# Sums by source kept in PSUM, nodes by features, through the whole stage

## The chip, the core and the metric

One NeuronCore of a Trainium2 chip runs one program. The metric is the device time of one execution in microseconds, as a median over runs. Five engines work beside each other and meet at semaphores: PE (TensorE, matrix products into PSUM), DVE (VectorE), ACT (ScalarE), POOL (GpSimd) and SP (SyncE, which here issues DMA). A product on PE has two operands: one is loaded into the array first (a LDWEIGHTS row, engine PEld in the profile), the other is streamed past it column by column (a MATMUL row). PE's clock is granted by the chip at one of two levels, 1.2 or 2.4 GHz; the profile shows it as 0.50 or 1.00.

## What is computed

A graph network of four layers over 6250 nodes and 106250 edges: SchNet-like filter convolution, GCN, edge attention and GINE, each behind a layer norm and with a residual. The change lies in the first layer's sum of messages over the source node:

```python
h = x @ w_in + b_in
Wij = ssp(f_ij @ w_f1 + b_f1) @ w_f2 + b_f2
Wij = Wij * rcut_ij[:, None]
x_ij = h[idx_j] * Wij
agg = jax.ops.segment_sum(x_ij, idx_i, num_segments=n_atoms)
out = ssp(agg @ w_o1 + b_o1) @ w_o2 + b_o2
```

`x_ij` has 64 features (F0) an edge, and `idx_i` is the edge's source.

## The kernel before

An earlier stage has sorted the edges by source and scattered their rows into a table in HBM (`Dr.by_src0`). A row ends in the 64 features of `x_ij`, the source's number and the target's. Nodes come in 49 blocks of 128 (NB), and the sorted table in 880 tiles of 128 rows; a block starts on a tile of its own, so every tile belongs to one block, and a table `K.srt_blk` says to which. Eight tiles make a group (G), so there are 110 groups (NG2). The stage is `sum_by_source`.

For each group, with four buffers (L) in turn:

- SP loads the rows of the eight tiles (L973, 264 KB), once PE has summed the group four before, and POOL has noted its numbers.
- POOL subtracts the tile's first node number from the source numbers (L997) and copies source and target (L998, L999).
- DVE compares the relative numbers with 0..127 (L1042): eight one-hot tiles of 128 edges by 128 nodes, fp32, in `hot`.
- ACT casts them to bytes (L1014) and issues their store (L1016); a later layer reads them.
- PE zeroes half of the PSUM tile `p_sum` with two products of a row of zeros (L1079), and then makes eight fp32 products (L1081), each in two passes. The tile's 64 features are the loaded operand, the one-hot tile is streamed, and the result, 64 features by 128 nodes, is added in PSUM to one of eight slots. The slot is the tile's block less the group's first block; its numbers are read into PE's registers (L68, `K.srt_slot`).
- DVE adds the eight slots to eight blocks of the accumulator `K.acc` in SBUF (L1051), 64 x 1024, from the group's first block on.

On DVE the comparison of group g + 2 stands behind the addition of group g, so that two groups are ahead of the additions. Before the first group DVE clears the whole of `K.acc` (L1031). PE waits for the comparison, and for the addition that frees the PSUM half.

Behind the stage, a barrier of all engines; then `sorted_row`, which starts with 14 transposes on PE (L1107), and `nodes_after_filter`, which reads `K.acc` as features by nodes. In the first stages of the kernel `nodes_before_filter` has products that the prediction compares with: L551 transposes 128 x 128, and L560 makes `x @ w_in`, with the nodes' 128 x 128 tile loaded and the 64 columns of `w_in` streamed, fp32.

Of the kernel before, what the change touches and what calls it, by code (L numbers as in the profile page):

```python
# [35 lines left out]
NB = -(-N // P)  # L36
NR = NB * P
NW = NR + P
G = 8
# [8 lines left out]
NG2 = T2 // G  # L48
# [4 lines left out]
F0 = 64  # L53
# [904 lines left out]
def sum_by_source(nc, K, Dr, s):  # L958

    L = 4  # L960
    rows = s.sb("rows", [P, L, G, XR - XM])
    hot, hot8 = s.sb("hot", [P, L, G, P]), s.sb("hot8", [P, L, G, P], U8)
    none16 = s.sb("none16", [1, 512], BF16)
    p_sum = s.ps("p_sum", [F0, 2, G, P])
    landed = [s.sem(f"landed{q}") for q in range(L)]
    stored = [s.sem(f"stored{q}") for q in range(L)]
    hot_ready, summed, added, tick, noted, cleared, rel_ready, packed = (
        s.sem(n) for n in ("hot", "summed", "added", "tick", "noted", "cleared", "rel", "packed"))
    with nc.Block() as block:
        @block.sync  # L970
        def _(sp):
            def load(g, q):
                nc.sync.dma_start(rows[:, q], Dr.by_src0[bass.ds(g * GE, GE), XM:XR].rearrange("(j p) f -> p j f", p=P)).then_inc(landed[q], 16)  # L973

            for q in range(L):
                load(q, q)
            def again(g, q):

                sp.wait_ge(summed, g - L + 1)
                nc.sync.sem_inc(tick, 1)  # L980
                sp.wait_ge(noted, g - L + 1)
                nc.sync.sem_inc(tick, 1)
                load(g, q)

            with nc.sync.Fori(1, NG2 // L) as i:
                for q in range(L):
                    again(i * L + q, q)
            for q in range(NG2 % L):
                again(NG2 // L * L + q, q)

        @block.gpsimd
        def _(pool):
            def note(g, q, loads):

                pool.wait_ge(landed[q], loads * 16)
                pool.sem_inc(tick, 1)
                nc.gpsimd.tensor_tensor(out=K.srt_rel[:, bass.ds(g * G, G)], in0=rows[:, q, :, F0], in1=K.base[:, bass.ds(g * G, G)], op=ALU.subtract).then_inc(rel_ready, 1)  # L997
                nc.gpsimd.tensor_copy(K.srt_f[:, bass.ds(g * G, G)], rows[:, q, :, F0])  # L998
                nc.gpsimd.tensor_copy(K.srt_dst[:, bass.ds(g * G, G)], rows[:, q, :, F0 + 1]).then_inc(noted, 1)  # L999

            with nc.gpsimd.Fori(0, NG2 // L) as i:
                for q in range(L):
                    note(i * L + q, q, i + 1)
            for q in range(NG2 % L):
                note(NG2 // L * L + q, q, NG2 // L + 1)

        @block.scalar
        def _(act):
            def keep(g, q, loads):

                act.wait_ge(hot_ready, g + 1)
                act.wait_ge(stored[q], loads * 16)
                act.sem_inc(tick, 1)
                nc.scalar.copy(hot8[:, q].rearrange("p j n -> p (j n)"), hot[:, q].rearrange("p j n -> p (j n)")).then_inc(packed, 1)  # L1014
                act.wait_ge(packed, g + L + 1)
                nc.scalar.dma_start(Dr.hots[bass.ds(g * P, P), :], hot8[:, q].rearrange("p j n -> p (j n)")).then_inc(stored[q], 16)  # L1016

            for q in range(L):
                act.sem_inc(stored[q], 16)
            with nc.scalar.Fori(0, NG2 // L) as i:  # L1020
                for q in range(L):
                    keep(i * L + q, q, i + 1)
            for q in range(NG2 % L):
                keep(NG2 // L * L + q, q, NG2 // L + 1)
            for q in range(L):
                act.wait_ge(stored[q], (NG2 - q + L - 1) // L * 16 + 16)

        @block.vector
        def _(dve):
            nc.vector.memset(none16[:], 0.0).then_inc(cleared, 1)  # L1030
            nc.vector.memset(K.acc[:], 0.0).then_inc(cleared, 1)  # L1031
            nc.vector.memset(K.srt_f[:, T2:TP], -1.0)
            nc.vector.memset(K.srt_rel[:, T2:TP], -1.0)
            dve.wait_ge(cleared, 2)

            def hots(g, q):

                rel = K.srt_rel[:, bass.ds(g * G, G)]
                dve.wait_ge(rel_ready, g + 1)
                dve.wait_ge(packed, g + 1)  # L1040
                dve.sem_inc(tick, 1)
                nc.vector.tensor_tensor(out=hot[:, q], in0=K.lane[:].unsqueeze(1).broadcast_to([P, G, P]),  # L1042
                                        in1=rel.unsqueeze(2).broadcast_to([P, G, P]), op=ALU.is_equal).then_inc(hot_ready, 1)

            def add(g, q):

                first = load_values(nc, DVE, K.srt_blk[0:1, bass.ds(g * G, 1)], NB)
                dve.wait_ge(summed, g + 1)
                dve.wait_ge(added, g + 2)
                window = K.acc[0:F0, bass.ds(first[0] * P, G * P)]  # L1050
                nc.vector.tensor_tensor(out=window, in0=window, in1=p_sum[:, q % 2].rearrange("p j n -> p (j n)"), op=ALU.add).then_inc(added, 1)  # L1051

            dve.sem_inc(added, 2)
            dve.sem_inc(packed, L)
            hots(0, 0)
            hots(1, 1)
            full = (NG2 - 2) // L
            with nc.vector.Fori(0, full) as i:
                for q in range(L):
                    add(i * L + q, q)  # L1060
                    hots(i * L + q + 2, (q + 2) % L)
            for g in range(full * L, NG2):
                add(g, g % L)
                if g + 2 < NG2:
                    hots(g + 2, (g + 2) % L)

        @block.tensor
        def _(pe):
            pe.wait_ge(cleared, 1)
            def sums(g, q, loads):  # L1070

                h = q % 2
                pe.wait_ge(landed[q], loads * 16)
                pe.sem_inc(tick, 1)
                slot = load_values(nc, PE, K.srt_slot[0:1, bass.ds(g * G, G)], G - 1)
                pe.wait_ge(hot_ready, g + 1)
                pe.wait_ge(added, g + 1)
                for b in range(2):
                    nc.tensor.matmul(p_sum[:, h, 4 * b:4 * b + 4, :].rearrange("p j n -> p (j n)"), none16[0:1, 0:F0], none16[0:1, :], start=True, stop=False, skip_group_check=True)  # L1079
                for j in range(G):  # L1080
                    mm = nc.tensor.matmul(p_sum[:, h, bass.ds(slot[j], 1), :].rearrange("p a n -> p (a n)"), rows[:, q, j, 0:F0], hot[:, q, j, :],  # L1081
                                          start=False, stop=False, skip_group_check=True)
                mm.then_inc(summed, 1)

            with nc.tensor.Fori(0, NG2 // L) as i:
                for q in range(L):
                    sums(i * L + q, q, i + 1)
            for q in range(NG2 % L):
                sums(NG2 // L * L + q, q, NG2 // L + 1)


def sorted_row(nc, K, Dr, s):
# [1338 lines left out]
def build(nc, A, out):  # L2431
# [14 lines left out]
    with Space(nc, "k") as k:  # L2446
# [123 lines left out]
```

## Time and profile before

| | |
|---|---|
| median of 3 runs | 5998.13 us (5988.32 to 6001.87) |
| the profiled execution | 5993.88 us |
| its span, first to last instruction | 5992.6 us |
| PE busy, whole span | 3470.1 us (58%) |
| DVE busy, whole span | 3513.0 us (59%) |
| POOL busy, whole span | 3794.2 us (63%) |
| the stage `sum_by_source` | about 1555 to 1854 us |
| in it, from 1555 to 1854: PE, DVE, POOL, ACT busy | 275.39, 264.77, 192.76, 115.00 us |

The stage is some 5% of the span, and one of ten or so that follow one another, each with another bound; the shares of the whole span tell little of it. Times in the rows are counted from the start of the span. A tile's name is the stage's prefix and the tile's own: `sum_p_sum` is `p_sum` of this stage and of later ones, so a row is told by its line. In a PE row, 128*64 and 128x128 stand for rows by columns of the loaded operand, and of the streamed one; in a windows row a number with (x) is busy time with its count of instructions. Ends of matrix products are modelled, so the distances between starts tell more than their lengths.

### The profile page before, as it was taken

Reading aid. Unit: us, or ns where it says so; the run is one execution under the profiler, and the core shown is the slowest. Engines: PE = TensorE matmul, PEld = TensorE weight load, DVE = VectorE, ACT = ScalarE, POOL = GpSimd, SP = SyncE. Lnnn points to the kernel's source line nnn. Section 1 sums busy time; section 2 is a strip of 40 time slices with the busy share of each in tenths; the row PEclk is TensorE's granted clock in tenths of the full one; section 3 lists DMA queues with packets and bytes.
Section 4 is the critical chain, followed back from the end, with each engine's and each line's share of the span. In section 5 each row is a group of like instructions: output and inputs, shape, how many; then the busy total and the mean of one; then the engine's idle time right before and its main releaser. Section 6 shows DMA issues by size and latency. Waiting matters only on the chain. (4 is left out here: it accounts for less than half of the span.)

```text
span 5992.6 us, 102085 instructions
## 1 busy us (share of the span) xinstructions
PE 3470.1 (58%) x21282; PEld 2679.2 (45%) x21283; DVE 3513.0 (59%) x8519; ACT 1717.7 (29%) x3922; POOL 3794.2 (63%) x3879
## 2 busy tenths in 40 slices
PE   7768888888696333333354444444146645566556
PEld 7646666666574333333342222222136533444434
DVE  9858888888697344333355555555554454444444
ACT  0235555555344000000022232332157621111112
POOL 0077777777562777777707777777235437777774
PEclk9879999999897565555575555555579977766788
DMA  3089999999462222121228999999657622222222
GB/s 93 17 252 277 280 280 280 278 279 283 127 156 73 54 52 53 52 52 52 52 78 281 293 286 289 291 292 290 123 163 202 177 63 58 57 58 58 58 58 53
DMA packets 937029, 939.40 MB, mean 157 GB/s; under 512 B 330232, under 2 KB 777930, under 8 KB 936842
## 3 DMA queue, kind: packets, MB, share of 16 engines
q1 hardware_dynamic: 770906, 549.05, 34.1%
q0 software_dynamic: 137776, 369.86, 19.4%
q10 hardware_dynamic: 28288, 19.84, 1.1%
q8 instruction: 21, 0.34, 0.0%
q14 instruction: 38, 0.31, 0.0%
HBM read 686.22 MB, written 252.06 MB: 157 GB/s over the span
## 5 line engine op out<-in xcount | busy, mean ns | idle before, releaser
L1583 POOL DMA_INDIRECT edges_kv<-kv,edges_idx x880 | 838.5, 953 | 407.7 <-issue 268.0
L951 POOL DMA_INDIRECT by_src<-edges_rows,edges_pos x832 | 900.1, 1082 | 269.3 <-issue 263.7
L2213 POOL DMA_INDIRECT sum_rows<-table,sum_idx x832 | 807.1, 970 | 348.5 <-issue 253.4
L1310 POOL DMA_INDIRECT sum_rows<-table,sum_idx x832 | 790.1, 950 | 361.3 <-issue 252.2
L1387 PE MATMUL sum_p_sum<-sum_hot,sum_rows 128*128 128x128 f32 x1664 | 387.2, 426 | 666.0 <-DMA sum_rows<-table,sum_idx 666.0
L1387 PEld LDWEIGHTS sum_p_sum<-sum_hot,sum_rows 128*128 128x128 f32 x1664 | 359.5, 328 | 693.8 <-issue 693.8
L2311 PE MATMUL sum_p_sum<-sum_hot,sum_msg 128*128 128x128 f32 x1664 | 374.3, 417 | 462.0 <-DVE a_acc L2272 455.9
L1682 DVE TENSOR_TENSOR edges_kv<-edges_kv,edges_p_e 128x512 f32<-128x512 f32 x440 | 282.6, 684 | 533.2 <-DMA edges_kv<-kv,edges_idx 504.5
L2311 PEld LDWEIGHTS sum_p_sum<-sum_hot,sum_msg 128*128 128x128 f32 x1664 | 349.1, 319 | 548.9 <-issue 548.9
L1366 DVE TENSOR_TENSOR a_acc<-a_acc,sum_p_sum 128x128 f32 x832 | 235.3, 283 | 550.1 <-PE sum_p_sum L1387 548.9
L723 PE MATMUL edges_p_attr<-k_wekv,edges_attr 128*128 128x256 f32 x1664 | 475.7, 436 | 101.8 <-ACT edges_rows L798 100.8
L1713 PE MATMUL edges_p_q<-q_q,edges_src_hotT 128*128 x2640 | 372.9, 285 | 110.4 <-issue 87.0
L2257 DVE TENSOR_TENSOR sum_msg<-sum_p_msg,sum_rows 128x512 f32<-128x512 f32 x208 | 134.0, 686 | 494.1 <-DMA sum_rows<-table,sum_idx 494.1
L723 PEld LDWEIGHTS edges_p_attr<-k_wekv,edges_attr 128*128 128x128 f32 x1664 | 340.9, 215 | 162.5 <-ACT edges_rows L798 114.6
L1896 POOL TENSOR_TENSOR sum_wv<-sum_vv,sum_wv 128x1024 f32<-128x1024 f32 x110 | 212.7, 1933 | 314.1 <-ACT sum_wv L1911 312.6
L1623 ACT COPY edges_p_e<-edges_ekv 128x512 f32<-128x512 f32 x440 | 258.2, 589 | 467.0 <-DVE edges_kv L1682 443.7
L798 ACT COPY edges_rows<-edges_p_attr 128x512 f32<-128x512 f32 x416 | 222.9, 585 | 546.2 <-DMA by_src<-edges_rows,edges_pos 529.1
L1713 PEld LDWEIGHTS edges_p_q<-q_q,edges_src_hotT 128*128 128x128 bf16 x2640 | 274.5, 104 | 232.0 <-issue 173.6
L1349 DVE TENSOR_SCALAR sum_hot<-k_lane,k_dst_f,k_ew 128x128 f32<-128x128 f32 x832 | 303.6, 366 | 88.8 <-issue 88.2
L1723 PE MATMUL edges_p_l<-k_ident,edges_score 128*64 128x128 f32 x110 | 43.1, 392 | 501.1 <-DVE edges_score L1690 501.1
L1325 ACT COPY sum_idx<-k_src_i 128x8 int32 (+1 forms) x104 | 20.2, 197 | 991.9 <-DMA sum_rows<-table,sum_idx 986.1
L2272 DVE TENSOR_TENSOR a_acc<-a_acc,sum_p_sum 128x128 f32 x832 | 239.6, 288 | 99.6 <-DVE a_acc L2272 6.3
(381 smaller groups left out, 7777.5 us busy)
## 6 DMA issues: line engine op xcount, KB each, us to landing
edges_ekv<-by_src SPq DMA_DIRECT2D x110, 1024.0 KB
v<-edges_kv SPq DMA_DIRECT2D x110, 512.0 KB, 4.0
sum_vv<-v SPq DMA_DIRECT2D x110, 512.0 KB, 3.9
edges_attr<-in_attr128T SPq DMA_DIRECT2D x104, 512.0 KB
edges_near<-h_in SPq DMA_DIRECT2D x832, 48.0 KB
sum_rows<-by_src SPq DMA_DIRECT2D x110, 264.0 KB, 3.0
edges_src_b<-rel SPq DMA_DIRECT2D x110, 256.0 KB
edges_dst_b<-dst SPq DMA_DIRECT2D x104, 256.0 KB
```

The costliest lines, as they stand in the source:

```text
L723: mm = nc.tensor.matmul(p_attr[:, c % 2, j, :], attr[:, q, (2 * c + j) * P:(2 * c + j + 1) * P], K.wekv[:], start=True, stop=True)
L951: nc.gpsimd.indirect_dma_start(Dr.by_src0, bass.IndirectOffsetOnAxis(pos[:, q, j:j + 1], 0), rows[:, q % 2, j, :], None).then_inc(scattere ...
L1310: nc.gpsimd.indirect_dma_start(rows[:, q, j, :], None, Dr.table, bass.IndirectOffsetOnAxis(idx[:, q, j:j + 1], 0)).then_inc(fetched[q], 16)
L1349: ins = nc.vector.tensor_scalar(hot[:, h, j, :], K.lane[:, 0:P], to, weight, ALU.is_equal, ALU.mult)
L1387: mm = nc.tensor.matmul(p_sum[:, c, j % 4, :], rows[:, q, j, :], hot[:, h, j, :], start=True, stop=True)
L1583: nc.gpsimd.indirect_dma_start(kv[:, q, j, :], None, Dr.kv, bass.IndirectOffsetOnAxis(idx[:, q, j:j + 1], 0)).then_inc(fetched[q], 16)
L1623: nc.scalar.copy(p_e[:, c % 2], ekv[:, q, 2 * c:2 * c + 2, :]).then_inc(e_ready, 1)
L1682: nc.vector.tensor_tensor(out=both, in0=both, in1=p_e[:, c % 2], op=ALU.add).then_inc(kv_ready, 1)
L1713: mm = nc.tensor.matmul(p_q[:, h, c, j % C, :], shot[:, h, j * P:(j + 1) * P], K.q[:, bass.ds(blk[j], 1), k, :].rearrange("p a d -> p (a d)"),
L2213: nc.gpsimd.indirect_dma_start(rows[:, q, j, :], None, Dr.table, bass.IndirectOffsetOnAxis(idx[:, q, j:j + 1], 0)).then_inc(fetched[q], 16)
L2272: nc.vector.tensor_tensor(out=place, in0=place, in1=p_sum[h][:, j // 4, j % 4, :], op=ALU.add).then_inc(added, 1)
L2311: mm = nc.tensor.matmul(p_sum[h][:, c, j % 4, :], msg[:, h, j, :], hot[:, h, j, :], start=True, stop=True)
```

## The change

`p_sum` becomes all of PSUM, 128 partitions by eight banks. Seven banks hold 56 column ranges of 64, one for each block: nodes by features. The seven are zeroed once, before the first group. The product is turned round: the one-hot tile is the loaded operand and the 64 features are streamed, and the result is added to the columns of the tile's block, whose number is read into PE's registers from `K.srt_blk`. There is no addition on DVE and no clearing of `K.acc`. `summed` starts at L instead of zero, so SP's wait reads `g + 1`, and DVE's comparison now waits for the group four before.

Behind the last group, DVE copies four of the seven banks to SBUF (`by_node`) and ACT three; PE turns the 49 blocks into PSUM, four to a bank, and DVE and ACT copy them in turn into `K.acc`, as features by nodes.

```diff
-    p_sum = s.ps("p_sum", [F0, 2, G, P])
+    by_node = s.sb("by_node", [P, 7, 512])
+    p_sum = s.ps("p_sum", [P, 8, 512])
+    p_block = p_sum[:].rearrange("p b (k f) -> p (b k) f", f=F0)
...
+    chunks = [(k, min(4, NB - 4 * k)) for k in range(-(-NB // 4))]
...
-                sp.wait_ge(summed, g - L + 1)
+                sp.wait_ge(summed, g + 1)
...
+            act.wait_ge(summed, NG2 + L)
+            for b in (1, 3, 5):
+                nc.scalar.copy(by_node[:, b, :], p_sum[:, b, :]).then_inc(odd_kept, 1)
+            for k, n in chunks[1::2]:
+                act.wait_ge(turned, k + 1)
+                nc.scalar.copy(K.acc[0:F0, 4 * k * P:(4 * k + n) * P], p_sum[0:F0, k % 8, 0:n * P]).then_inc(odd_turned, 1)
...
-            nc.vector.memset(K.acc[:], 0.0).then_inc(cleared, 1)
...
+                dve.wait_ge(summed, g + 1)
+                dve.sem_inc(tick, 1)
                 nc.vector.tensor_tensor(out=hot[:, q], in0=K.lane[:].unsqueeze(1).broadcast_to([P, G, P]),
                                         in1=rel.unsqueeze(2).broadcast_to([P, G, P]), op=ALU.is_equal).then_inc(hot_ready, 1)
...
-                window = K.acc[0:F0, bass.ds(first[0] * P, G * P)]
-                nc.vector.tensor_tensor(out=window, in0=window, in1=p_sum[:, q % 2].rearrange("p j n -> p (j n)"), op=ALU.add).then_inc(added, 1)
...
+            dve.wait_ge(summed, NG2 + L)
+            for b in (0, 2, 4, 6):
+                nc.vector.tensor_copy(by_node[:, b, :], p_sum[:, b, :]).then_inc(even_kept, 1)
+            for k, n in chunks[0::2]:
+                dve.wait_ge(turned, k + 1)
+                nc.vector.tensor_copy(K.acc[0:F0, 4 * k * P:(4 * k + n) * P], p_sum[0:F0, k % 8, 0:n * P]).then_inc(even_turned, 1)
...
+            for b in range(7):
+                nc.tensor.matmul(p_sum[:, b, :], none16[0:1, 0:P], none16[0:1, :], start=True, stop=False, skip_group_check=True)
+            pe.sem_inc(summed, L)
...
-                slot = load_values(nc, PE, K.srt_slot[0:1, bass.ds(g * G, G)], G - 1)
+                block_of = load_values(nc, PE, K.srt_blk[0:1, bass.ds(g * G, G)], NB)
...
-                pe.wait_ge(added, g + 1)
-                for b in range(2):
-                    nc.tensor.matmul(p_sum[:, h, 4 * b:4 * b + 4, :].rearrange("p j n -> p (j n)"), none16[0:1, 0:F0], none16[0:1, :], start=True, stop=False, skip_group_check=True)
                 for j in range(G):
-                    mm = nc.tensor.matmul(p_sum[:, h, bass.ds(slot[j], 1), :].rearrange("p a n -> p (a n)"), rows[:, q, j, 0:F0], hot[:, q, j, :],
+                    mm = nc.tensor.matmul(p_block[:, bass.ds(block_of[j], 1), :].rearrange("p a f -> p (a f)"), hot[:, q, j, :], rows[:, q, j, 0:F0],
                                           start=False, stop=False, skip_group_check=True)
...
+            pe.wait_ge(even_kept, 4)
+            pe.wait_ge(odd_kept, 3)
+            for k, n in chunks:
+                if k >= 8:
+                    pe.wait_ge(even_turned if k % 2 == 0 else odd_turned, (k - 8) // 2 + 1)
+                for r in range(n):
+                    b = 4 * k + r
+                    tr = nc.tensor.transpose(p_sum[0:F0, k % 8, r * P:(r + 1) * P], by_node[:, b // 8, b % 8 * F0:(b % 8 + 1) * F0], K.ident[:])
+                tr.then_inc(turned, 1)
```

The order of the instructions follows. A row is the line, the instruction, what it writes from what it reads, and the size of what it writes; ISA and REGISTER_ALU rows work out addresses in registers, and brackets name the semaphores waited for. On PE, inside the loop, the second group of four, up to its first product. Before:

```order
L68 ISA [waits sum0_landed1]
L68 TENSOR_LOAD k_srt_slot
L1076 REGISTER_ALU
L1079 MATMUL sum0_p_sum<-sum0_none16 64x512 [waits sum0_added,sum0_hot]
L1079 MATMUL sum0_p_sum<-sum0_none16 64x512
L1081 ISA
L1081 MATMUL sum0_p_sum<-sum0_hot,sum0_rows 64x128
```

After:

```order
L68 ISA
L68 TENSOR_LOAD k_srt_blk
L1081 REGISTER_ALU [waits sum0_landed1]
L1083 ISA [waits sum0_hot]
L1083 MATMUL sum0_p_sum<-sum0_rows,sum0_hot 128x64
```

The two zeroing products and the wait for DVE's addition are gone; the result is 128 by 64 instead of 64 by 128. The ISA and MATMUL pair repeats eight times a group in both.

On DVE, from the start of the stage to the end of the first round. Before:

```order
L1031 MEMSET a1_acc 128x7296
L1032 MEMSET o_srt_f 128x16
L1033 MEMSET o_srt_rel 128x16
L1042 TENSOR_TENSOR sum0_hot<-k_lane,o_srt_rel 128x1024 [waits sum0_cleared,sum0_rel,sum0_packed]
L1042 TENSOR_TENSOR sum0_hot<-k_lane,o_srt_rel 128x1024 [waits sum0_rel,sum0_packed]
L1058 UNCONDITIONAL_BRANCH
L1058 ISA
L68 TENSOR_LOAD k_srt_blk
L1048 REGISTER_ALU
L1049 REGISTER_ALU [waits sum0_summed]
L1051 ISA [waits sum0_added]
L1051 TENSOR_TENSOR a1_acc<-a1_acc,sum0_p_sum 64x1024
```

After:

```order
L1042 MEMSET o_srt_f 128x16
L1043 MEMSET o_srt_rel 128x16
L1057 UNCONDITIONAL_BRANCH
L1057 ISA
L1053 ISA [waits sum0_rel,sum0_packed,sum0_summed]
L1053 TENSOR_TENSOR sum0_hot<-k_lane,o_srt_rel 128x1024
L1048 REGISTER_ALU
```

The clearing of `a1_acc` and the addition are gone, and with them the read of the group's first block (L68); comparisons follow one another, and each now waits for `summed` too.

On PE, from the last product to the next stage's transposes before, and into the new transposes after. Before:

```order
L1081 ISA
L1081 MATMUL sum0_p_sum<-sum0_hot,sum0_rows 64x128
L969 UNCONDITIONAL_BRANCH
L1103 UNCONDITIONAL_BRANCH [waits barrier_Pool_Activation_PE_DVE_SP_release]
L1107 MATMUL row_p_t<-k_ident,o_srt_f 128x128 x7
L1107 MATMUL row_p_t<-k_ident,o_srt_rel 128x128 x7
```

After:

```order
L1083 MATMUL sum0_p_sum<-sum0_rows,sum0_hot 128x64
L1099 MATMUL sum0_p_sum<-k_ident,sum0_by_node 64x128 [waits sum0_odd_kept,sum0_even_kept]
L1099 MATMUL sum0_p_sum<-k_ident,sum0_by_node 64x128 x31
L1099 MATMUL sum0_p_sum<-k_ident,sum0_by_node 64x128 [waits sum0_even_turned]
L1099 MATMUL sum0_p_sum<-k_ident,sum0_by_node 64x128 x3
L1099 MATMUL sum0_p_sum<-k_ident,sum0_by_node 64x128 [waits sum0_odd_turned]
```

Between the last product and the end of the stage there now stand 49 transposes, the first of which waits for the copies of all seven banks.

## Rows read from the trace of the kernel before

**Rows 1.** The page's first line.

```profile
span 5992.6 us, 102085 instructions
```

**Rows 2.** The stage's lines: count, ns min/median/max, first and last start; L973's landing.

```profile
L1042 DVE TENSOR_TENSOR sum_hot<-k_lane,o_srt_rel x110: 1209/1209/1226, 1563.6 to 1848.8; 128x1024 f32<-128x1024 f32 x110
...
L1051 DVE TENSOR_TENSOR a_acc<-a_acc,sum_p_sum x110: 1211/1214/1214, 1569.7 to 1852.7; 64x1024 f32 x110
...
L1079 PE MATMUL sum_p_sum<-sum_none x220: 371/374/631, 1564.8 to 1850.3; 1*64 1x512 bf16 x110
...
L1081 PE MATMUL sum_p_sum<-sum_hot,sum_rows x1760: 272/273/476, 1565.8 to 1852.3; 128*64 128x128 f32 x196
...
L997 POOL TENSOR_TENSOR o_srt_rel<-sum_rows,k_base x110: 204/1458/1974, 1560.7 to 1845.6; 128x8 f32 x108, 128x8 f32<-128x8 f32 x2
...
DMA to landing us min/median/max: 2.9/3.0/4.7
```

**Rows 3.** Timeline, one round: start us, length us, engine, line, out<-in, count, [idle].

```profile
1692.65 1.21 DVE L1051 TENSOR_TENSOR a_acc<-a_acc,sum_p_sum 64x1024 f32 x1
...
1692.81 0.59 PE L1079 MATMUL sum_p_sum<-sum_none 1*64 1x512 bf16 x2 [0.30 <-DVE sum_hot L1042]
...
1693.33 1.96 PE L1081 MATMUL sum_p_sum<-sum_hot,sum_rows 128*64 128x128 f32 x16
...
1693.79 1.21 DVE L1042 TENSOR_TENSOR sum_hot<-k_lane,o_srt_rel 128x1024 f32<-128x1024 f32 x1
```

**Rows 4.** Waits, 1580 to 1850 us: total us, times, longest.

```profile
PEld sum_p_sum L1079 <- DVE sum_hot L1042: 32.6, 103, 0.6
DVE a_acc L1051 <- PE sum_p_sum L1081: 22.1, 53, 0.6
```

**Rows 5.** Timeline of the stage's start.

```profile
1557.05 6.14 DVE L1031 MEMSET a_acc<- 128x7296 f32 x1 [1.47 <-issue]
...
1560.74 0.21 POOL L997 TENSOR_TENSOR o_srt_rel<-sum_rows,k_base 128x8 f32 x1 [16.42 <-DMA sum_rows<-by_src]
...
1563.57 2.36 DVE L1042 TENSOR_TENSOR sum_hot<-k_lane,o_srt_rel 128x1024 f32<-128x1024 f32 x2 [0.33 <-DVEq L1054]
...
1564.99 1.05 ACT L1014 CAST sum_hot<-sum_hot 128x1024 uint8<-128x1024 f32 x1 [36.49 <-DVE sum_hot L1042]
...
1565.83 3.67 PE L1081 MATMUL sum_p_sum<-sum_hot,sum_rows 128*64 128x128 f32 x16
...
1566.85 1.04 ACT L1014 CAST sum_hot<-sum_hot 128x1024 uint8<-128x1024 f32 x1 [0.81 <-ACT sum_hot L1014]
...
1569.44 1.06 PE L1079 MATMUL sum_p_sum<-sum_none 1*64 1x512 bf16 x2
```

**Rows 6.** Timeline of PE near 281 us, and L560's own line.

```profile
281.37 3.25 PE L560 MATMUL nodes_p_y<-k_w_in,nodes_hT 128*128 128x64 f32 x14 [0.47 <-DVE nodes_hT L580]
284.41 1.70 PE L551 MATMUL nodes_p_t<-k_ident,nodes_h 128*128 128x128 f32 x7
...
L560 PE MATMUL nodes_p_y<-k_w_in,nodes_hT x98: 314/421/476, 267.6 to 300.0; 128*128 128x64 f32 x98
```

**Rows 7.** Windows: length, busy us of PE, PEld, DVE, ACT, POOL; PEclk, DMA, GB/s.

```profile
1555.00:1565.00 10.00, 0.15 (x1) 0.15 (x2) 7.89 (x6) 0.01 (x1) 2.21 (x11) 0.50 0.59 108
1565.00:1580.00 15.00, 14.70 (x75) 10.71 (x75) 8.67 (x8) 4.88 (x5) 3.36 (x8) 0.69 0.37 90
1650.00:1700.00 50.00, 47.87 (x354) 36.21 (x352) 45.88 (x40) 19.87 (x19) 34.90 (x58) 1.00 0.66 156
267.00:300.00 33.00, 29.43 (x136) 28.03 (x135) 28.66 (x44) 12.76 (x33) 0.00 (x0) 0.50 0.19 53
4500.00:4600.00 100.00, 68.10 (x498) 60.15 (x499) 46.69 (x88) 74.08 (x148) 56.17 (x30) 1.00 0.71 201
```

**Rows 8.** Timeline just behind the stage.

```profile
1854.22 0.96 PE L1107 MATMUL row_p_t<-k_ident,o_srt_f 128*128 128x128 f32 x7 [1.68 <-PEq L969]
...
1854.88 1.16 DVE L1128 COPY row_turned<-row_p_t 128x512 f32<-128x512 f32 x2 [0.24 <-PE row_p_t L1107]
```

More of the change, by code:

```diff
@@ L963, in sum_by_source @@
     none16 = s.sb("none16", [1, 512], BF16)
-    p_sum = s.ps("p_sum", [F0, 2, G, P])
+    by_node = s.sb("by_node", [P, 7, 512])
+    p_sum = s.ps("p_sum", [P, 8, 512])
+    p_block = p_sum[:].rearrange("p b (k f) -> p (b k) f", f=F0)
     landed = [s.sem(f"landed{q}") for q in range(L)]
     stored = [s.sem(f"stored{q}") for q in range(L)]
-    hot_ready, summed, added, tick, noted, cleared, rel_ready, packed = (
-        s.sem(n) for n in ("hot", "summed", "added", "tick", "noted", "cleared", "rel", "packed"))
+    hot_ready, summed, tick, noted, cleared, rel_ready, packed = (
+        s.sem(n) for n in ("hot", "summed", "tick", "noted", "cleared", "rel", "packed"))
+    even_kept, odd_kept, turned, even_turned, odd_turned = (
+        s.sem(n) for n in ("even_kept", "odd_kept", "turned", "even_turned", "odd_turned"))
+    chunks = [(k, min(4, NB - 4 * k)) for k in range(-(-NB // 4))]
     with nc.Block() as block:
@@ L1030, in _ @@
             nc.vector.memset(none16[:], 0.0).then_inc(cleared, 1)
-            nc.vector.memset(K.acc[:], 0.0).then_inc(cleared, 1)
             nc.vector.memset(K.srt_f[:, T2:TP], -1.0)
             nc.vector.memset(K.srt_rel[:, T2:TP], -1.0)
-            dve.wait_ge(cleared, 2)
             def hots(g, q):
@@ L1041, in hots @@
                 dve.sem_inc(tick, 1)
+                dve.wait_ge(summed, g + 1)
+                dve.sem_inc(tick, 1)
                 nc.vector.tensor_tensor(out=hot[:, q], in0=K.lane[:].unsqueeze(1).broadcast_to([P, G, P]),
                                         in1=rel.unsqueeze(2).broadcast_to([P, G, P]), op=ALU.is_equal).then_inc(hot_ready, 1)
[L1045 to L1049, printed above, removed]
-                window = K.acc[0:F0, bass.ds(first[0] * P, G * P)]
-                nc.vector.tensor_tensor(out=window, in0=window, in1=p_sum[:, q % 2].rearrange("p j n -> p (j n)"), op=ALU.add).then_inc(added, 1)
-            dve.sem_inc(added, 2)
             dve.sem_inc(packed, L)
[L1055 to L1058, printed above, removed]
+            with nc.vector.Fori(0, NG2 // L) as i:
                 for q in range(L):
[L1060 to L1065, printed above, removed]
+                    hots(i * L + q, q)
+            for q in range(NG2 % L):
+                hots(NG2 // L * L + q, q)
+            dve.wait_ge(summed, NG2 + L)
[4 more added lines that the diff above has]
+                nc.vector.tensor_copy(K.acc[0:F0, 4 * k * P:(4 * k + n) * P], p_sum[0:F0, k % 8, 0:n * P]).then_inc(even_turned, 1)
         @block.tensor
@@ L1069, in _ @@
             pe.wait_ge(cleared, 1)
+            for b in range(7):
+                nc.tensor.matmul(p_sum[:, b, :], none16[0:1, 0:P], none16[0:1, :], start=True, stop=False, skip_group_check=True)
+            pe.sem_inc(summed, L)
             def sums(g, q, loads):
-                h = q % 2
+                block_of = load_values(nc, PE, K.srt_blk[0:1, bass.ds(g * G, G)], NB)
                 pe.wait_ge(landed[q], loads * 16)
                 pe.sem_inc(tick, 1)
-                slot = load_values(nc, PE, K.srt_slot[0:1, bass.ds(g * G, G)], G - 1)
                 pe.wait_ge(hot_ready, g + 1)
-                pe.wait_ge(added, g + 1)
-                for b in range(2):
-                    nc.tensor.matmul(p_sum[:, h, 4 * b:4 * b + 4, :].rearrange("p j n -> p (j n)"), none16[0:1, 0:F0], none16[0:1, :], start=True, stop=False, skip_group_check=True)
                 for j in range(G):
-                    mm = nc.tensor.matmul(p_sum[:, h, bass.ds(slot[j], 1), :].rearrange("p a n -> p (a n)"), rows[:, q, j, 0:F0], hot[:, q, j, :],
+                    mm = nc.tensor.matmul(p_block[:, bass.ds(block_of[j], 1), :].rearrange("p a f -> p (a f)"), hot[:, q, j, :], rows[:, q, j, 0:F0],
                                           start=False, stop=False, skip_group_check=True)
```

## The prediction

> **What bounds the kernel now.** Read the page's first line first: the span is 5992.6 us on one core [rows 1]. The groups of the stage's four lines come next [rows 2]: 110 groups, each with one comparison on DVE that makes eight one-hot tiles (L1042, 1209 ns), two PE instructions that zero a PSUM half (L1079, 220 in all), eight fp32 products of two passes each (L1081, 1760 passes in all), and one DVE addition into the accumulator (L1051, 1214 ns). The additions start at 1569.7 and 1852.7 us, so a group costs (1852.7 - 1569.7)/109 = 2.60 us.
>
> One round of the timeline shows why [rows 3]. DVE does 1.21 + 1.21 us, nearly back to back. On PE the products (1.96 us) start 1693.33 - 1692.81 = 0.52 us behind the start of the zeroing, so a group asks PE for 0.52 + 1.96 = 2.5 us. The waits say that the two engines are nearly level: over 270 us DVE's addition waited 22.1 us for PE, and PE's zeroing waited 32.6 us for DVE [rows 4]. Taking the addition from DVE alone would leave PE at 2.5; the change takes work from both, and so looks like a sure gain. What decides is the speed at which PE then runs.
>
> **What the change takes away.** The 110 additions and the 6.14 us memset of the accumulator leave DVE; the 220 zeroings become 7 at the start, while the first rows are on their way. At the start POOL has the first row numbers at 1560.95, yet DVE begins its comparison at 1563.57, behind the memset [rows 5]. It would now begin at 1561.1, and the first product at about 1561.1 + 1.21 + 0.2 = 1562.5. DVE's demand falls to 1.21 us a group. ACT's two casts in a row at the start are 1566.85 - 1564.99 = 1.86 us apart [rows 5]; that is what ACT asks of a group.
>
> **What it does to PE, the step that matters.** Each product is turned round: the one-hot tile (128 columns) is now the loaded operand, and the 64 features are what is streamed. The number of passes stays at 1760. A pass does not become shorter. At the lower clock the present passes (64 columns loaded, 128 streamed) are (3.67 - 0.476)/15 = 0.213 us apart [rows 2, 5]. The kernel has the new form already, in L560 (128 x 128 loaded, 64 streamed, fp32): 14 passes in 3.25 us with a last one of at most 0.476, so (3.25 - 0.476)/13 = 0.213 us [rows 6]. At the higher clock the present ones are (1.96 - 0.273)/15 = 0.1125 us apart [rows 2, 3].
>
> So everything hangs on the clock. The stage begins at 0.50, 1.2 GHz; between 1565 and 1580 the mean is 0.69, and from then on it is 1.00, 2.4 GHz [rows 7]. That rise came while PE did passes with 128 streamed columns. Compare the stretch from 267 to 300 us, where most passes are L560's: PE was busy 29.43 of 33 us, 89%, and the granted clock was 0.50 throughout. Between 4500 and 4600 us PE was busy 68% only, with passes of 136 streamed columns (L2001), and the clock was 1.00 [rows 1, 7]. Busy time by the records therefore does not tell the clock; the stretches differ in the width that is streamed. In the new form half as many columns are streamed per pass in the same 0.213 us, and in rows 6 PE runs such passes in a row, mixed with full-width transposes (L551, 7 in 1.70 us), without a rise. I take it that the changed stage stays at 1.2 GHz from its start to the last product.
>
> The Trainium skill says otherwise, read plainly: "TensorE: Matmul & The Clock Gate", Part 1, has the clock released by sustained busyness of the engine and taken back by idle gaps, and a PE that never waits would by that rule be at 2.4 GHz. The trace agrees for the stage as it is and not for the stretch at 267 us. By that rule the time would be that of the first rival below.
>
> At 1.2 GHz a group costs PE 16 x 0.2133 = 3.413 us. That exceeds DVE's 1.21 and ACT's 1.86, and four row buffers give a load, its landing of 3.0 us [rows 2], the subtraction and the comparison more than 10 us, so PE never waits. Nothing that the change removes is on that path any more. Products: 1562.5 + 110 x 3.413 + 0.3 = 1938.3 us.
>
> **The end of the stage.** Now the last addition ends at 1852.7 + 1.2 = 1853.9 [rows 2]. After the change, four copies of 128 x 512 on DVE come first (a pair of 512 and 384 columns took 1.16 us, so about 0.69 each: 2.8 us with 0.24 of waiting in front [rows 8]; ACT's three lie beside them). Then 49 transposes, each one pass: at 0.213 us, as in L551 [rows 6], 10.5 us and 0.3 to fill; the copies back lie beside them, except for the last, about 0.5 with its wait. End: 1938.3 + 3.0 + 0.2 + 10.8 + 0.5 = 1952.8, which is 98.9 later than 1853.9. If the clock rises during the transposes, up to 49 x (0.213 - 0.109) = 5 us of this go; 0.109 is from seven transposes at the higher clock, (0.96 - 0.3)/6 [rows 8]. The next stage starts with 14 more transposes, now at the higher clock; at the lower one they take 14 x 0.104 = 1.5 us more, and I add 2 for them and what follows, nothing if the clock has risen.
>
> **The sum.** 98.9 + 2 = +101 us. The profiled execution took 5993.88 us (1.3 us around its span), which makes 6095; the median of the runs before, 5998.13, is 4.25 above that execution, so on the scale of the medians 6099. I take one off for the chance that the clock rises in the tail: 6098. A row that could add: at the lower clock the first zeroing began at 1569.44, while the last product before it had begun at 1565.83 + 15 x 0.213 = 1569.03; that is 0.41 us from start to start where 0.213 was due [rows 5]. If the change of group left such a 0.2 us hole in the new stage, 110 x 0.2 = 22 us come on top. I take zero: inside a group the queue shows no such hole, and the new stage has no instruction of another kind between groups; the hole is the upper bound, 6120. Below, 7 us go if the clock rises early in the transposes.
>
> **The rivals.** (1) The clock does rise to 2.4 GHz in the stage, and stays. Then PE asks 16 x 0.1125 = 1.8 us a group, ACT 1.86, and the loop of a row buffer, landing 3.0 + subtraction 1.46 (POOL's L997, the median) [rows 2] + comparison 1.21 + products 1.96 + four hand-overs of 0.24 (an estimate, from the wait in rows 8) = 8.6, divided by four buffers 2.1. With 2.2 a group (between 1.86 and today's 2.5): 1562.5 + 242 + 14.3 (four groups at the lower clock first, up to 1.2 more each, and a tail of 9.5) = 1819, against 1853.9: 35 us faster, 5963. It is the case that ends on the other side. It decides as soon as the engine is granted the higher clock with 64-column passes: anything under (1853.9 - 1562.5 - 14.3)/110 = 2.5 us a group gains. For it: PE would be without gaps, and the stage did rise before. Against it: the passes of rows 6, and in rows 7 the stretch at 267 us, the nearest that the trace has to the new form. (2) The clock goes up and down; from 1565 to 1580 us the mean was 0.69 [rows 7], between the levels. With half of the groups at 3.41 and half at 2.2, 2.8 on average: 1562.5 + 308 + 13 = 1884, 30 us slower, 6028. (3) The wide load isn't hidden: were load and stream to add up, 0.32 us a pass, 188 us more than forecast. The 14 passes in 3.25 us of rows 6 exclude it.
>
> **How the numbers follow.** I give the forecast 0.87, the risen clock 0.08, the changing clock 0.04, and 0.01 to something else of no effect. The first case's own range is 6086 (7 us less for the tail's clock and 5 for the scatter of the medians) to 6124 (the 22 us of holes and a little more than the sum); it holds more than 8 in 10 alone, so that is the range. A measurement of this kernel can tell about 0.2%, 12 us, from no change. Slower by more: 0.87 + 0.04 = 0.91; faster by more: 0.08; within: 0.01.
>
> **What would show it.** In the profile after: a granted clock of 0.50 from about 1557 to the transposes; a PE that is busy without waits, with products 0.213 us apart and groups 3.41 apart; DVE at about a third of the stage; SP's and POOL's waits longer; the next stage's transposes near 1953. Wrong if the clock's column reads 1.00 in the middle of the stage, if groups come at 2.2 us, or if DVE, ACT or the landing rows end PE's waits. The hole between groups shows as a step of more than 0.213 us at every sixteenth pass.

## The result and the profile after

The kernel after takes 6088.07 us (median of 7 runs, 6079.19 to 6090.32), against 5993.71 for the kernel before (8 runs on the same chip): 1.0152 of its time, interval 1.0140 to 1.0163. That is 91 us slower (84 to 98). Ratios and intervals are of means, and leave out the runs of a slower state that some executions fall into. Its profiled execution took 6087.92 us, 94.0 more than that of before. The forecast was 6098, with a range from 6086: the direction is right, and the time lies 10 us below the forecast, near the low end of the range.

The page's first line and its line of the new product (busy us, mean ns; idle before, with its cause):

```profile
span 6086.4 us, 101310 instructions
...
L1083 PE MATMUL sum_p_sum<-sum_rows,sum_hot 128*128 128x64 f32 x1760 | 375.7, 421 | 3.9 <-DVE sum_hot L1053 3.9
```

Among its 1760 passes PE was idle once, 3.9 us ahead of the first. The windows answer [rows 7]:

```profile
1555.00:1565.00 10.00, 3.78 (x10) 1.46 (x11) 1.86 (x5) 0.56 (x1) 1.64 (x7) 0.50 0.58 108
1565.00:1580.00 15.00, 15.00 (x72) 15.00 (x72) 6.65 (x6) 5.71 (x6) 4.10 (x15) 0.50 0.44 109
1650.00:1700.00 50.00, 50.00 (x236) 50.00 (x235) 18.39 (x15) 14.80 (x15) 7.11 (x45) 0.50 0.52 117
1850.00:1900.00 50.00, 50.00 (x236) 50.00 (x236) 17.25 (x15) 15.67 (x15) 6.81 (x44) 0.50 0.53 120
1927.00:1960.00 33.00, 25.14 (x133) 22.62 (x132) 14.63 (x28) 7.13 (x11) 0.92 (x6) 0.66 0.13 34
```

PE is busy 50.00 of 50 us, and its clock stays at 0.50, the 1.2 GHz level. DVE needs 18 of 50 us where it needed 46. So both engines' work fell as the change intends, and the time of the stage is now the number of passes times the length of a pass at the lower clock. The waits from 1580 to 1930 us (DMA queue's last) have no row for PE any more, in place of [rows 4]:

```profile
POOL o_srt_rel L1002 <- DMA sum_rows<-by_src: 302.4, 103, 3.4
ACT sum_hot L1019 <- DVE sum_hot L1053: 244.0, 103, 2.9
DVE sum_hot L1053 <- POOL o_srt_rel L1002: 225.4, 103, 2.7
...
SPq L985 <- PE sum_p_sum L1083: 258.1, 102, 2.9
```

SP waits for PE to give a row buffer back, POOL for the rows, DVE for POOL and ACT for DVE: everything waits for PE. The products' own line and the timeline of the start and the end answer [rows 2, 5 and 8]:

```profile
L1083 PE MATMUL sum_p_sum<-sum_rows,sum_hot x1760: 421/421/471, 1564.4 to 1939.7; 128*128 128x64 f32 x196
```

```profile
1562.42 0.21 POOL L1002 TENSOR_TENSOR o_srt_rel<-sum_rows,k_base 128x8 f32 x1 [16.44 <-DMA sum_rows<-by_src]
...
1563.02 1.22 DVE L1053 TENSOR_TENSOR sum_hot<-k_lane,o_srt_rel 128x1024 f32<-128x1024 f32 x1 [5.67 <-POOL o_srt_rel L1002]
...
1564.38 1.97 PE L1083 MATMUL sum_p_sum<-sum_rows,sum_hot 128*128 128x64 f32 x8 [3.87 <-DVE sum_hot L1053]
...
1940.15 2.48 DVE L1064 COPY sum_by_node<-sum_p_sum 128x512 f32<-128x512 f32 x4 [8.64 <-PE sum_p_sum L1083]
...
1942.68 8.18 PE L1099 MATMUL sum_p_sum<-k_ident,sum_by_node 128*64 128x128 f32 x49 [2.58 <-DVE sum_by_node L1064]
...
1951.67 0.96 PE L1118 MATMUL row_p_t<-k_ident,o_srt_f 128*128 128x128 f32 x7 [0.81 <-PEq L974]
```

110 groups less one pass lie between 1564.4 and 1939.7, 109.94 groups: 3.414 us each. The next stage's transposes begin at 1951.67 where they began at 1854.22 [rows 8]: 97.5 us later.

### The profile page after: what moved, and what is told of

Read it like the earlier page. It is cut to its first block and busy times, and to the rows that moved or that the text cites. A ratio compares the mean times of both kernels' runs of the same rounds, so it can differ in the third digit from the quotient of the medians.

```text
span 6086.4 us, 101310 instructions
## 1 busy us (share of the span) xinstructions
PE 3587.0 (59%) x21118; PEld 2856.1 (47%) x21119; DVE 3391.3 (56%) x8419; ACT 1722.3 (28%) x3931; POOL 3657.2 (60%) x3879
## 5 line engine op out<-in xcount | busy, mean ns | idle before, releaser
L1321 POOL DMA_INDIRECT sum_rows<-table,sum_idx x832 | 789.6, 949 | 378.9 <-issue 252.8
L1377 DVE TENSOR_TENSOR a_acc<-a_acc,sum_p_sum 128x128 f32 x832 | 235.3, 283 | 551.8 <-PE sum_p_sum L1398 548.9
L1083 PE MATMUL sum_p_sum<-sum_rows,sum_hot 128*128 128x64 f32 x1760 | 375.7, 421 | 3.9 <-DVE sum_hot L1053 3.9
L1083 PEld LDWEIGHTS sum_p_sum<-sum_rows,sum_hot 128*128 128x128 f32 x1760 | 375.5, 333 | 4.8 <-issue 4.8
```

The lines of the kernel that those rows point to most:

```text
L1083: mm = nc.tensor.matmul(p_block[:, bass.ds(block_of[j], 1), :].rearrange("p a f -> p (a f)"), hot[:, q, j, :], rows[:, q, j, 0:F0], start= ...
L1321: nc.gpsimd.indirect_dma_start(rows[:, q, j, :], None, Dr.table, bass.IndirectOffsetOnAxis(idx[:, q, j:j + 1], 0)).then_inc(fetched[q], 16)
```

## The experiments

**Theory A**, of the prediction: a turned pass is as long as its 128-column load lets it be, and the stage is slow because passes that stream 64 columns do not get PE the higher clock. **Rivals**: the clock would have risen, had the stage begun at the higher one (the start is to blame); the stage has a floor of its own above 2.6 us a group; the load is no limit. The table gives, for each profile, us a group (first to last product, by 109.94) and the stage (first product to the next stage's first transpose).

| kernel | us a group | stage, us | clock, 1650 to 1700 |
|---|---|---|---|
| before | 2.606 | 288.4 | 1.00 |
| after | 3.414 | 387.3 | 0.50 |
| warm-up and filler | 2.251 | 259.5 | 1.00 |
| warm-up alone | 3.359 | 380.6 | 0.50 |
| filler alone | 3.731 | 422.1 | 0.50 |
| half of the load | 2.204 | 252.8 | 0.78 |
| numbers of two groups at once | 2.165 | 248.5 | 1.00 |
| filler of four products | 2.249 | 259.2 | 1.00 |
| filler of one row | 4.114 | 463.9 | 0.50 |

**Warm-up and filler.** The clearing products now feed all 128 rows, twelve more of 512 columns follow, and each group begins with one such product into the eighth bank, which nothing reads.

```diff
-    none16 = s.sb("none16", [1, 512], BF16)
+    none16 = s.sb("none16", [P, 512], BF16)
...
+            for _ in range(12):
+                nc.tensor.matmul(p_sum[:, 7, :], none16[:, 0:P], none16[:], start=True, stop=True, skip_group_check=True)
...
+                nc.tensor.matmul(p_sum[:, 7, :], none16[:, 0:P], none16[:], start=True, stop=True, skip_group_check=True)
                 pe.wait_ge(hot_ready, g + 1)
```

> The changed kernel, with PE given wide bf16 streams of zeros into the unused eighth bank: the 7 zeroings made with 128 rows and 12 more products of 128 x 512 before the first group (19 x 0.427 = 8.1 us, ending near 1565.5), and one more such product in every group. Nothing of the result changes. Theory A (the sum's own 64-column passes do not bring the clock up, and everything lost is the clock): granted clock 1.00 in the stage, passes 0.109 us apart instead of 0.213, groups 2.1 to 2.4 us apart, so the stage is 110 x 1.0 to 1.3 us = 110 to 145 us shorter and the time 5945 to 5980 us, below the kernel before. Rival B (the wide fp32 load takes 0.213 us a pass whatever the clock): clock 1.00 but groups still 3.4 us apart or more, 6090 to 6115 us. Rival C (the clock follows busyness alone, and the changed kernel had PE busy without gaps and still 0.50, so something else holds it down): clock stays at 0.50, a filler costs 0.427 us a group, 6088 + 47 + a few = 6140 us.

5967.78 us (4 runs), 0.9939 of the kernel before (0.9923 to 0.9956): faster than both. Windows of it:

```profile
1565.00:1580.00 15.00, 13.91 (x82) 9.36 (x82) 6.06 (x8) 4.18 (x4) 4.78 (x15) 0.87 0.66 135
1650.00:1700.00 50.00, 47.66 (x378) 42.68 (x378) 27.09 (x23) 23.27 (x23) 10.39 (x66) 1.00 0.79 177
```

The stage's same 1760 passes, with 110 products of no use on top, take 387.3 - 259.5 = 128 us less than in the kernel after (the two stages are compared by their profiles, as the runs come from different chips). The floor above 2.6 us is excluded: a group takes 2.25.

**Each half alone.** First the warm-up without the filler of each group; then that filler without the warm-up, with the clearing by one row as in the kernel after.

> As the one with a filler in each group, without the fillers: only the wide streams before the first group. It asks whether a clock that was brought up stays up under 64-column passes alone. Theory A: 1.00 at first, and it falls back to 0.50 in the stage and does not come back; 5965 us if it never falls, 6085 if it falls at once; I expect it to fall within the first ten groups, near 6080 us. Rival C (busyness alone, gaps bring it down): at the higher clock PE waits 0.2 to 0.4 us a group, which is less than it waited at 1.00 in the stage of the kernel before the wide sums, so it should stay up, near 5965 us.

> One filler of 128 x 512 bf16 zeros in every group, but no wide streams before the first one (the 7 zeroings with one row, as in the changed kernel). Theory A, where what is streamed matters: the mix of 64-column passes and one filler is still not enough to bring the clock up from 0.50 (my guess, from the stretch of L560 and L551 at 267 us, which was such a mix), groups 3.413 + 0.427 = 3.84 us apart, 6088 + 47 = 6135 us. If the fillers alone bring it up, 5960 to 5980 us as with the warm start.

6090.62 and 6128.35 us. Windows of the first, then one of the second:

```profile
1565.00:1580.00 15.00, 11.95 (x65) 7.62 (x66) 5.18 (x7) 3.55 (x4) 4.33 (x12) 0.78 0.55 109
1580.00:1600.00 20.00, 19.12 (x105) 18.73 (x105) 8.57 (x7) 7.95 (x8) 3.50 (x22) 0.63 0.64 147
1600.00:1650.00 50.00, 50.00 (x237) 50.00 (x236) 18.39 (x15) 15.44 (x15) 6.97 (x45) 0.50 0.53 120
```

```profile
1650.00:1700.00 50.00, 50.00 (x230) 48.83 (x230) 15.94 (x13) 14.45 (x14) 6.13 (x39) 0.50 0.46 109
```

The first did get the higher clock and had lost it by 1600 us, and from there on PE was never idle: the start is not to blame. Nor were the short waits that PE had while at the higher level: with more of them, busy 68.10 of 100 us, PE keeps 1.00 in the stage of L2001 [rows 7]. The second never got it. At the lower level the filler is a plain cost, 3.731 - 3.414 = 0.32 us a group. So the clock has to be won and then held.

**Half of the load.** The loaded one-hot tile is cut to 64 columns, so the sums of the upper 64 nodes of every block are left out.

```diff
-                    mm = nc.tensor.matmul(p_block[:, bass.ds(block_of[j], 1), :].rearrange("p a f -> p (a f)"), hot[:, q, j, :], rows[:, q, j, 0:F0],
+                    mm = nc.tensor.matmul(p_block[0:F0, bass.ds(block_of[j], 1), :].rearrange("p a f -> p (a f)"), hot[:, q, j, 0:F0], rows[:, q, j, 0:F0],
```

> The changed kernel with only 64 of the 128 columns of each one-hot tile loaded: the sums of nodes 64 to 127 of each block are left out. Streamed are 64 columns, as before. Theory A with its second half (at the lower clock a pass lasts as long as the load of its 128 fp32 columns): passes 0.107 us apart at 0.50, PE no longer the bound, groups 2.1 to 2.4 us apart, 5950 to 5985 us, whatever the clock then does. If a pass had a floor of its own at 0.213 us (issue, or two cycles of something else), groups stay at 3.41 and the time at 6088.

5964.87 us. PE's timeline (loads at the start, products later), a window and the top PE rows of the waits from 1600 to 1800 us:

```profile
1580.63 1.78 PEld L1083 LDWEIGHTS sum_p_sum<-sum_rows,sum_hot 128*64 128x64 f32 x16 [4.82 <-issue]
...
1702.81 1.19 PE L1083 MATMUL sum_p_sum<-sum_rows,sum_hot 128*64 128x64 f32 x16 [0.42 <-issue]
1705.32 1.78 PE L1083 MATMUL sum_p_sum<-sum_rows,sum_hot 128*64 128x64 f32 x16 [1.31 <-issue]
```

```profile
1650.00:1700.00 50.00, 34.74 (x362) 31.38 (x360) 27.90 (x24) 23.50 (x23) 10.97 (x69) 0.78 0.80 181
```

```profile
PEld sum_p_sum L1083 <- issue: 72.6, 90, 1.6
PE sum_p_sum L1083 <- issue: 56.0, 76, 1.4
```

Sixteen passes take 1.2 to 1.8 us in these rows, at a clock that goes up and down, instead of 3.41, although they stream the same columns. At one level, 0.50 from 1580 to 1585 us, sixteen loads take 1.78 us, where the full loads of the one-row filler's run below take 3.49 at 0.50: the load set the length of a pass. The Trainium skill, "TensorE: Matmul & The Clock Gate", Part 2, "LDWEIGHTS (loading the stationary operand)", has a load's time follow its number of columns; the halving agrees with that in proportion. And PE, busy 35 of 50 us, got a mean clock of 0.78, where a PE busy 50 of 50 got 0.50. These passes stream 64 columns as well, and the higher level came for a part of the time: the width of a pass alone does not keep the clock down. The same columns went by in half of the time; what in that the clock follows, no run shows. What holds PE up now is its own queue ("issue"), which fetches eight numbers and walks the loop.

**The queue as the next limit.** Warm-up and filler, and the block numbers of two groups read in one go.

```diff
-                block_of = load_values(nc, PE, K.srt_blk[0:1, bass.ds(g * G, G)], NB)
+                if q % 2 == 0:
+                    pair[:] = load_values(nc, PE, K.srt_blk[0:1, bass.ds(g * G, 2 * G)], NB)
+                block_of = pair[q % 2 * G:q % 2 * G + G]
```

> The version with the warm-up and one 512-column filler product in each group, and the block numbers of two groups are now read in one go (sixteen numbers every second group) instead of eight numbers in each. In the run with filler and warm-up a group took 2.25 us at a granted clock of 1.00, although its passes follow each other 0.113 us apart: 16 x 0.113 + 0.21 for the filler = 2.02. Theory A (at the higher clock TensorE's own sequencer, which fetches the block numbers and walks the loop, is the next limit; in the kernel before its cycle was 2.29 us on the mean): half the fixed cost of the fetches goes, a group falls to 2.0 to 2.15 us, the stage ends 11 to 27 us earlier and the kernel takes 0.9955 to 0.998 of the time with the single fetch, near 5945 to 5957. Rival (the limit is the buffers' ring or ScalarE's packing at 2.2 us a group): nothing changes, 2.25 us and near 5968.

5961.15 us, the median of 12 runs that spread widely (5948.79 to 6083.97); 0.9942 of before (0.9916 to 0.9969): not to be told from the single fetch. A group fell from 2.251 to 2.165 us, 9.5 us in the stage, less than the 11 to 27 expected. The reason stands in the fetch's rows (ns min/median/max, 1600 to 1800 us), with the single fetch and with the paired one:

```profile
L68 PEldq TENSOR_LOAD <-k_srt_blk x89: 588/651/935, 1600.6 to 1799.5; - x89
```

```profile
L68 PEldq TENSOR_LOAD <-k_srt_blk x47: 1102/1293/1450, 1599.9 to 1799.9; - x47
```

Sixteen numbers take about twice what eight take: 1.29 against 0.65 us at the median, 1.25 against 0.70 on the mean, so that the fetch saves some (2 x 0.70 - 1.25)/2 = 0.07 us a group, most of the 0.086 by which the group fell. The fetch costs by the number, not by the call. What holds the last 0.15 us above the passes' own 2.02 was not settled.

**What kind of filler holds the clock.** Four products of 128 columns in place of one of 512, and one of 512 columns that feeds a single row.

```diff
+                for c in range(4):
+                    nc.tensor.matmul(p_sum[:, 7, c * P:(c + 1) * P], none16[:, 0:P], none16[:, c * P:(c + 1) * P], start=True, stop=True, skip_group_check=True)
```

```diff
+                nc.tensor.matmul(p_sum[:, 7, :], none16[0:1, 0:P], none16[0:1, :], start=True, stop=True, skip_group_check=True)
```

> Warm-up as before; the filler of each group is four products of 128 columns each instead of one of 512, so that as many columns are streamed and none of them in one long product. Theory A (what holds the clock is that TensorE streams more of the time, and it is the columns that count and not one long product): the granted clock stays at 1.00 between 1600 and 1800 us, a group takes 2.25 to 2.45 us, total 5965 to 5990. Rival (only a long uninterrupted stream holds it): the clock falls to 0.50 as in the run with the warm-up alone, a group takes 3.41 + 0.43 = 3.84 us and more, total 6130 to 6150.

> Warm-up as before; the filler of each group streams the same 512 columns, but of one row instead of 128 rows (one of the 128 rows of the array is fed). If the time for which columns are streamed is all that counts: clock 1.00 between 1600 and 1800 us, a group 2.25 us, total near 5968. If the rows that are fed count too (in the kernel after the seven one-row products of 512 columns that clear the sums did not lift the clock, nor could they alone): the clock falls to 0.50, a group takes 3.41 + 0.43 = 3.84 us, total 6128 to 6135. Between the two theory A makes no choice; I hold the second for somewhat likelier, 6 to 4.

5965.20 and 6180.58 us. Windows of the first, then windows and timeline of the second:

```profile
1650.00:1700.00 50.00, 47.64 (x443) 45.82 (x443) 27.48 (x23) 23.00 (x22) 10.38 (x66) 1.00 0.78 178
```

```profile
1565.00:1580.00 15.00, 12.35 (x57) 8.19 (x58) 5.17 (x7) 4.18 (x4) 4.74 (x15) 0.73 0.56 117
1650.00:1700.00 50.00, 50.00 (x207) 43.35 (x207) 15.07 (x13) 12.54 (x12) 5.66 (x36) 0.50 0.40 96
```

```profile
1703.49 3.49 PEld L1086 LDWEIGHTS sum_p_sum<-sum_rows,sum_hot 128*128 128x128 f32 x16 [0.44 <-issue]
1707.10 0.10 PEld L1083 LDWEIGHTS sum_p_sum<-sum_none 1*128 1x128 bf16 x1
1707.63 3.49 PEld L1086 LDWEIGHTS sum_p_sum<-sum_rows,sum_hot 128*128 128x128 f32 x16 [0.44 <-issue]
```

A long product is not needed. But the same 512 columns fed by one row instead of 128 let the clock fall, although it had risen at the start. So streamed columns, by which the prediction went, are not enough; that the rows that are fed count as well is the reading that fits. The one-row filler also missed its figure, 4.14 us a group (1703.49 to 1707.63) for 3.84: the load behind it waits for about the filler's length (1707.63, 0.53 behind the filler's start, 0.44 of it idle). Behind the 128-row filler at the same level (filler alone), the next load starts with the filler's product, both at 1707.54, and runs beside it. The one-row filler thus differs in two things, the rows and the held-up load, and no run parts them.

**The six microseconds behind the stage.** From the next stage on, the kernel after ran 97.5 to some 101 us behind the kernel before, and 99.8 at the first weighted sum. In the stage of the weighted sums (L2001, L2012 after), which the change does not touch, this fell to 93.9 at the last. Both kernels unchanged, again:

> The kernel before, unchanged, profiled a second time. In its first profile the stage of the weighted sums (from L2001's first to its last product) took 371.6 us; in the kernel after and in the seven experiments, whose code there is the same, 365.7 to 366.1. Theory (scatter of one execution): 365 to 367 us now, and the stage of the sums by source ends near 1854 as before. Rival (the change moves something in that later stage and gives 6 us back): 371 to 372 us again.

> The kernel before, unchanged, a third time, as a second sample of the same question. Theory (scatter): the stage of the weighted sums takes 365 to 367 us. Rival (given back by the change): 371 to 372 us.

> The kernel after, unchanged, a second time and timed: what its size is on another chip. Granted clock 0.50 from the first product to the transposes, a group 3.41 us, the stage 97 to 98 us longer than in the kernel before, later stages unchanged; the ratio 1.0152 to 1.0165 if the 6 us of the first pair of profiles were scatter of the profile of before, and near 1.0155 or a little less if the change gives them back.

That stage took 371.6, 371.7 and 371.5 us in three profiles of before, 365.7 and 366.1 in two of after: no scatter. The ratio of the second comparison is 1.0164 (1.0147 to 1.0181; 6070.99 against 5980.18 us, another chip). One figure expected of it missed: the stage of the sums by source took 386.4 us, against 285.6 and 284.9 in the kernel before, 101 us more and not 97 to 98. The kernel before had the higher clock sooner in these two profiles, 1.00 from 1565 to 1580 us where the first had 0.69 [rows 7]. So the ratio came out as for scatter, and it is the stage's own time in the profiles that answers the question. Then the kernel before with idle code behind the stage's last group, on PE (49 transposes), or on DVE and ACT (eleven fills, nine copies):

```diff
+            pe.wait_ge(added, NG2 + 2)
+            for b in range(49):
+                nc.tensor.transpose(p_sum[0:F0, 0, b % 8, :], rows[:, 0, 0, 0:F0], K.ident[:])
```

```diff
+            for c in range(9):
+                nc.scalar.copy(by_node[:, 1 + c // 4, c % 4 * P:c % 4 * P + P], K.lane[:])
...
+            for c in range(11):
+                nc.vector.memset(by_node[:, 0, c * 40:c * 40 + 40], 0.0)
```

> The kernel before, with 49 transposes of no use on TensorE behind the stage's last product (as many as the kernel after has there), everything else as before. They cost the stage 49 x 0.11 = 5 to 6 us at the higher clock and are repaid nowhere by themselves. The question is the stage of the weighted sums: 371.5 to 371.7 us in three profiles of the kernel before, 365.7 to 366.1 in two of the kernel after, with the same instructions of the same lengths. If the amount of TensorE's code ahead of that stage decides it: near 366 us. If not: near 371.6 us, and it is left to the rest of the change.

> The kernel before, with eleven small fills on VectorE and nine small copies on ScalarE of no use behind the stage's last group (about as many as the kernel after has there), and the tile that they write; some 1 to 2 us more in the stage. If the amount of code on these two engines ahead of the stage of the weighted sums decides the 5.7 us: that stage takes near 366 us. If not: near 371.6 us.

These took 5996.49 and 5999.72 us, one run each, against 5992.91 for the kernel before. The stage of the weighted sums took 366.0 us with the code on PE and 371.3 with the code on DVE and ACT. Its products' line, with first and last start (they stream 136 columns), and PE's waits in 320 us of the stage, of the third profile of before, of the second of after, and of before with the transposes:

```profile
L2001 PE MATMUL sum_p_sum<-sum_wv,sum_hot x1760: 278/280/594, 4392.0 to 4763.3; 128*128 128x136 f32 x196
...
PE sum_p_sum L2001 <- ACT sum_p_sum L1923: 51.4, 45, 1.3
PE sum_p_sum L2001 <- POOL sum_wv L1896: 43.7, 50, 1.3
PE sum_p_ex L1987 <- issue: 6.8, 23, 0.3
```

```profile
L2012 PE MATMUL sum_p_sum<-sum_wv,sum_hot x1760: 278/280/593, 4493.9 to 4859.7; 128*128 128x136 f32 x196
...
PE sum_p_sum L2012 <- POOL sum_wv L1907: 61.3, 69, 1.0
PE sum_p_sum L2012 <- ACT sum_p_sum L1934: 34.8, 27, 1.4
```

```profile
L2004 PE MATMUL sum_p_sum<-sum_wv,sum_hot x1760: 278/279/593, 4413.7 to 4779.5; 128*128 128x136 f32 x196
...
PE sum_p_sum L2004 <- POOL sum_wv L1899: 62.8, 70, 1.4
PE sum_p_sum L2004 <- ACT sum_p_sum L1926: 33.5, 26, 1.4
```

A wait of PE's queue, 0.3 us once in a round of four groups (23 in 320 us), is there in the first and in neither of the others; with the code on DVE and ACT it is there as before (6.8 us, 23 times). It lies at the jump back: from the end of the loop's branch to PE's next address computation (L1985) it is 0.40 us at the median in the four profiles at 371 to 372 us, and 0.17 in the profiles at 366. The 5.7 us are 0.21 us in each of the 27 rounds. Code on PE, 2500 us earlier and long done, took it away. That it is the place of the loop in PE's code is the reading that fits; no run shows the place itself. The Trainium skill, "Runtime: NRT & Kernel Launch", "Instruction fetch mechanics", has a taken branch wait for its target's code when that is no longer held; a wait once a round, at the jump back, agrees with it in kind.

## Why the prediction came out as it did

**The limit: as forecast.** It said that the turned pass stays 0.213 us, load-bound, and that PE runs without gaps at 3.413 us a group. Measured 3.414, with no hole between groups; half of the load shortened the pass.

**The clock: as forecast, its reason right in part.** 0.50 from the start to the transposes, as read from the stretch at 267 us in [rows 7]. The rivals fall: the changing clock by the constant 0.50, the risen clock by that and by the warm-up alone, which did get 2.4 GHz and lost it, the load that isn't hidden by the 3.414 us. The Trainium skill's rule in "TensorE: Matmul & The Clock Gate", Part 1, read plainly, is that of the first rival, 5963 us; here 50.00 busy of 50 did not release the clock. The reason given, the streamed width, held for the filler with 128 rows; it failed for the one with a single row, and for the passes with half of the load, which are as narrow and got 0.78.

**The sum: the step that failed.** Forecast and measured, profile against profile:

| term | forecast | measured |
|---|---|---|
| first product | 1562.5 | 1564.4 |
| products end, copies begin | 1938.3 | 1940.1 |
| 49 transposes | 10.8 us | 8.18 us |
| next stage begins | +98.9 | +97.5 |
| the next stage's first transposes, at the lower clock | +2 | 0.96 us for seven, as before |
| stages behind | 0 | +2.5 by 2000 us, then -6 in the weighted sums |
| span | +101 | +93.8 |
| from the profile to the median | +4.25 | 0 |

The loads came 1.7 us later in this execution. The clock rose within the tail, which the working had put as possible, 5 us in all; 2.6 came. The 2 us for the next stage did not come in its transposes, but 2.5 came just behind them, so that the kernel was 100.0 us behind at 2000 us. Two steps were wrong outright. One is that 98.9 + 2 = +101 was carried to the end of the kernel unaltered: the stage of the weighted sums gave 5.7 us back, in both pairs of profiles, by an effect of PE's code that the trace of before shows only as an "issue" wait, and of which the trace could not say that a change elsewhere would take it away. The other is that the difference of a median of three runs from one profile, 4.25 us, was taken for a scale: of eight runs the median is 5993.71, 0.17 below the profile. Without these two the forecast would have been 6098 - 5.7 - 4.4 = 6088. That this meets the measured time to the microsecond is luck: the smaller misses of the table, late loads, a shorter tail and the one taken off, cancel. The upper bound of 22 us for a hole between groups was not touched.

## What to carry to other kernels

Before an operand is swapped, work out both lengths of a pass, that of the loaded and that of the streamed operand, at both levels of the clock, and look for a stretch of the trace with passes of the new form: the clock there told more here than the engines' busy time. A change that removes work may remove what kept the clock up; some products of no use, fed by all rows as here, can then be worth more than they cost, once the higher level is won at the start. And take the scale from more than three runs: a few us of difference between a profile and a median are scatter, and a few more can come from code that is only moved.

## What was not expected of the hardware

At the lower clock a product that feeds one row holds up the next 128-row load for about its length (0.44 us of idle loading a group); one that feeds 128 rows does not. A PE that is busy 50.00 of 50 us with loads of 128 columns can stay at the lower clock for 375 us. A fetch of numbers into PE's registers costs 0.65 us for eight and 1.29 for sixteen. And 49 instructions added to PE's code made a loop 2500 us later 1.5% faster (366.0 for 371.6 us).
